# Softplus tail made sequence by sequence in the recurrence of a selective scan

## What was changed

The first block now also replaces v by max(v, 0) on VectorE, after |v| is made. The second block makes exp and log of the tail one sequence at a time: for sequence 0 before the recurrence, behind the high part, and for sequence b + 1 among the units of sequence b (exp at unit 4, log at unit 6). GpSimd adds the tail to DELTA (unit 9). ScalarE's table set is named by hand at the start of the block, and the large passes on ScalarE and VectorE are gone.

```diff
+                    def positive(b):
+                        seq = slice(b * SEQ, b * SEQ + SEQ)
+                        dve.wait_ge(abs_done, b + 1)
+                        nc.vector.tensor_scalar(DELTA[:, :, seq], DELTA[:, :, seq], 0.0, None, ALU.max).then_inc(positive_done, 1)
...
                             absolute(b - 2)
+                        if b >= 3:
+                            positive(b - 3)
                     absolute(SEQS - 2)
+                    positive(SEQS - 3)
                     absolute(SEQS - 1)
+                    positive(SEQS - 2)
+                    positive(SEQS - 1)
...
-                        act.wait_ge(sp_done, SP_AT[g][b // 8])
+                        act.wait_ge(sp_done, b + 1)
...
-                    for g, hf in ORDER:
-                        nc.scalar.activation(tail[:, g, piece(hf)], tail[:, g, piece(hf)], ACT.Exp, scale=-1.0).then_inc(exp_done, 1)
+                    def tail_exp(b):
+                        seq = slice(b * SEQ, b * SEQ + SEQ)
+                        nc.scalar.activation(tail[:, :, seq], tail[:, :, seq], ACT.Exp, scale=-1.0).then_inc(exp_done, 1)
+
+                    def tail_log(b):
+                        seq = slice(b * SEQ, b * SEQ + SEQ)
+                        act.wait_ge(exp_done, b + 1)
+                        nc.scalar.activation(tail[:, :, seq], tail[:, :, seq], ACT.Ln, bias=1.0).then_inc(ln_ready, 1)
+
+                    act.preload_act_table_set("natural_log_exp_and_others")
+                    high_part(0)
+                    tail_exp(0)
                     nc.scalar.activation(A[:, :, :], A[:, :, :], ACT.Exp).then_inc(a_ready, 1)
-                    high_part(0)
-                    for i, (g, hf) in enumerate(ORDER):
-                        act.wait_ge(exp_done, i + 1)
-                        nc.scalar.activation(tail[:, g, piece(hf)], tail[:, g, piece(hf)], ACT.Ln, bias=1.0).then_inc(ln_ready, 1)
+                    tail_log(0)
...
-                        if k % PER == 1 and k // PER + 1 < SEQS:
-                            high_part(k // PER + 1)
+                        b, at = divmod(k, PER)
+                        if at == 1 and b + 1 < SEQS:
+                            high_part(b + 1)
+                        if at == 4 and b + 1 < SEQS:
+                            tail_exp(b + 1)
+                        if at == 6 and b + 1 < SEQS:
+                            tail_log(b + 1)
...
-                    for i, (g, hf) in enumerate(ORDER):
-                        dve.wait_ge(ln_ready, i + 1)
-                        at = piece(hf)
-                        nc.vector.scalar_tensor_tensor(out=DELTA[:, g, at], in0=DELTA[:, g, at], scalar=0.0, in1=tail[:, g, at],
-                                                       op0=ALU.max, op1=ALU.add).then_inc(sp_done, 1)
...
+                    def add_tail(b):
+                        seq = slice(b * SEQ, b * SEQ + SEQ)
+                        pool.wait_ge(ln_ready, b + 1)
+                        nc.gpsimd.tensor_tensor(DELTA[:, :, seq], DELTA[:, :, seq], tail[:, :, seq], ALU.add).then_inc(sp_done, 1)
+
                     low_parts(0)
+                    add_tail(0)
                     step_input(0, 0)
...
+                        if at == 9 and b + 1 < SEQS:
+                            add_tail(b + 1)
```

More of the change, by code:

```diff
@@ L198, in selective_scan @@
             normed, turned, xnt_ready, projected = sem("normed"), sem("turned"), sem("xnt_ready"), sem("projected")
-            uc_ready, z_ready, raw_made, raw_ready, abs_done = (
-                sem(s) for s in ("uc_ready", "z_ready", "raw_made", "raw_ready", "abs_done"))
+            uc_ready, z_ready, raw_made, raw_ready, abs_done, positive_done = (
+                sem(s) for s in ("uc_ready", "z_ready", "raw_made", "raw_ready", "abs_done", "positive_done"))
             with nc.Block() as block:
@@ L309, in _ @@
                             absolute(b - 2)
+                        if b >= 3:
+                            positive(b - 3)
                     absolute(SEQS - 2)
+                    positive(SEQS - 3)
                     absolute(SEQS - 1)
+                    positive(SEQS - 2)
+                    positive(SEQS - 1)
                     dve.wait_ge(placed, TERMS + 3 * G)
-                    dve.wait_ge(abs_done, SEQS)
+                    dve.wait_ge(positive_done, SEQS)
                 @block.tensor
@@ L415, in selective_scan @@
             RING = 3
-            PIECE = TOK // 2
             parts = [isb(f"T{s}", [P, G * SEQ], BF16) for s in range(TERMS)]
@@ L436, in selective_scan @@
             ROWS_IN = 16 * 4 * TERMS
[L438 to L442, removed]
             with nc.Block() as block:
@@ L631, in step_input @@
                     def step_input(b, g):
-                        pool.wait_ge(sp_done, SP_AT[g][b // 8])
+                        pool.wait_ge(sp_done, b + 1)
                         need(pool, dBu_done, PER * (b - 1) + CH * g + CH)
```

## The computation

```python
uc = silu(conv(u))                                  # per head: (B, L, Di)
dt, Bm, Cm = split(einsum('hbld,hed->hble', uc, x_proj_w))
delta = jax.nn.softplus(einsum('hblr,hdr->hbld', dt, dt_proj_w) + dt_proj_b)
A = -jnp.exp(A_log)
def step(h, inp):
    d, b, c, uu = inp
    dA = jnp.exp(d[..., None] * A[:, None, :, :])
    h = dA * h + (d * uu)[..., None] * b[:, :, None, :]
    y = jnp.sum(h * c[:, :, None, :], axis=-1)
    return (h, y)
y = scan(step) + uc * D
out = einsum(y * silu(z), out_proj_w)
```

## The kernel as it stood

| what | value |
|---|---|
| time, median of 3 runs | 4567.06 us (4564.09 to 4567.58) |
| the profiled execution's own time / its span | 4563.17 us / 4561.4 us |
| PE busy | 4151.4 us (91%) |
| DVE busy | 3686.5 us (81%) |
| ACT busy | 3310.8 us (73%) |
| POOL busy | 2579.3 us (57%) |
| DVE busy between 230 and 580 us (inside the recurrence) | 346.23 of 350 us |
| ACT busy between 230 and 580 us | 262.77 of 350 us |

### One profiled run, no edit

The page is one execution under the profiler, slowest core; times in us unless marked ns, Lnnn a source line. Parts: engine busy times, 40 slices in busy tenths (PEclk is TensorE's granted clock), DMA queues, the critical chain, the costliest instruction groups (busy, mean ns, idle before and its releaser), DMA issues. The chain is left out here.

```text
span 4561.4 us, 146871 instructions
## 1 busy us (share of the span) xinstructions
PE 4151.4 (91%) x58830; PEld 3056.0 (67%) x58830; DVE 3686.5 (81%) x7146; ACT 3310.8 (73%) x6164; POOL 2579.3 (57%) x3075
## 2 busy tenths in 40 slices
PE   6888877899499998999999999999989999999996
PEld 4666655677267776777767777777767777677775
DVE  4999966566488887888878888888878888888884
ACT  5777722455378887888878887788878888788885
POOL 1777733111266665666656666666656666566662
PEclk8999978899799999999999999999999999999997
DMA  1000010433111111211111111111111111111111
GB/s 28 15 15 15 11 23 6 58 56 55 51 51 35 42 34 48 52 34 35 42 48 44 43 35 45 45 43 42 34 47 48 38 35 43 47 35 43 33 39 53
DMA packets 188693, 176.18 MB, mean 39 GB/s; under 512 B 130927, under 2 KB 171128, under 8 KB 177144
## 3 DMA queue, kind: packets, MB, share of 16 engines
q1 hardware_dynamic: 184952, 166.45, 15.6%
q10 hardware_dynamic: 3072, 0.40, 0.1%
HBM read 23.82 MB, written 4.20 MB: 6 GB/s over the span
## 5 line engine op out<-in xcount | busy, mean ns | idle before, releaser
L2297 POOL TENSOR_TENSOR l_qk<-l_qk,l_t 128x512 f32<-128x512 f32 x768 | 973.3, 1273 | 563.2 <-DVE l_t L2114 562.8
L1756 PE MATMUL l_ps_w<-l_Wqkv,l_sT 128*128 128x512 f32 x2304 | 1157.3, 611 | 24.2 <-DVE l_t L2114 11.9
L2326 POOL TENSOR_TENSOR l_qk<-l_qk,l_rn 128x512 f32<-128x512 f32 x768 | 798.6, 1050 | 21.4
L1942 ACT ACTIVATE l_sq<-l_ps_w 128x512 f32<-128x512 f32 x768 | 460.6, 600 | 225.1 <-PE l_ps_w L1756 219.4
L1756 PEld LDWEIGHTS l_ps_w<-l_Wqkv,l_sT 128*128 128x128 f32 x2304 | 394.4, 191 | 254.3 <-issue 188.6
L2099 DVE TENSOR_REDUCE l_n<-l_sq 128x8 f32<-128x512 f32 x768 | 509.4, 674 | 66.7 <-ACT l_sq L1942 50.5
L1766 PE MATMUL l_ps_t<-ident,l_qk 128*128 128x128 f32 x3072 | 471.3, 276 | 10.7 <-POOL l_qk L2326 4.1
L1766 PEld LDWEIGHTS l_ps_t<-ident,l_qk 128*128 128x128 f32 x3072 | 354.8, 141 | 99.8 <-issue 78.1
L1818 PE MATMUL l_ps_o<-l_PTz,l_Vs 128*64 128x64 f32 x6144 | 404.7, 229 | 9.2 <-issue 7.9
L1818 PEld LDWEIGHTS l_ps_o<-l_PTz,l_Vs 128*64 128x64 f32 x6144 | 315.0, 138 | 128.3 <-ACT l_PTz L1983 80.9
L1818 PE MATMUL l_ps_o<-l_PTz,l_V 128*64 128x64 f32 x6144 | 386.9, 223 | 12.1 <-issue 12.1
(11 more groups left out here) (279 smaller groups left out, 9552.2 us busy)
## 6 DMA issues: line engine op xcount, KB each, us to landing
l_Vs<-l_V SPq DMA_DIRECT2D x96, 768.0 KB, 5.4
l_Vs<-l_V SPq DMA_DIRECT2D x96, 128.0 KB, 5.3
l_Wqkv<-in_w_qkv_dram SPq DMA_DIRECT2D x12, 768.0 KB, 4.8
m_stack<-m_T SPq DMA_DIRECT2D x192, 32.0 KB, 1.9
a_qs<-a_qs SPq DMA_DIRECT2D x96, 64.0 KB
a_ks<-a_ks SPq DMA_DIRECT2D x32, 192.0 KB
l_xs<-X SPq DMA_DIRECT2D x96, 64.0 KB
l_xf<-X SPq DMA_DIRECT2D x96, 64.0 KB
```

What stands on the lines that cost most here:

```text
L1756: nc.tensor.matmul(ps_w[j % 2][:, :], sT[:, t * P:t * P + P], Wqkv[:, c * CH:c * CH + CH], start=True, stop=True).then_inc(qkv_made, 1)
L1942: nc.scalar.activation(sq[c % 2][:, :], ps_w[j % 2][:, :], ACT.Square).then_inc(sq_done, 1)
L2297: nc.gpsimd.tensor_tensor(qk[:, 4 * t + c, :], qk[:, 4 * t + c, :], t2[c % 2][:, :], ALU.add).then_inc(roped, 1)
L2326: nc.gpsimd.tensor_tensor(v, v, rn[:, t, HC * c:HC * c + HC].unsqueeze(2).to_broadcast([P, HC, D]), ALU.mult).then_inc(scaled, 1)
```

## On the chip

The edit hardly moved the run time (-0.2%).

The changed kernel took 4558.91 us, median of 20 runs (4544.77 to 4566.7), against 4565.98 us for the kernel before, 20 runs beside it (4555.1 to 4582.27). The two medians are 7.1 us apart. The ratio is 0.998, 95% interval 0.9971 to 0.9989; on 4565.98 us that is 9.1 us less (5.0 to 13.2). The time lies in the forecast range; by the ratio the gain is right at the bound of 0.2%, and the interval reaches to both sides of it.

The account below looks back on a forecast made before the run. VectorE was taken to pace the recurrence (busy 346.23 of 350 us) but to wait at its start. Terms: -8.7 + 1.2 + 0.3 = -7.2 us, so about 4560 us, range 4555.5 to 4564.5.

Parts of the forecast that it names:

- the bound of 0.2%: Whole kernel: faster by over 0.2% (below 4557.9 us) chance 0.19, within 0.2% 0.77, slower 0.04.
- all three terms: First scan of the second block 8.7 us earlier, first block's end +1.2 us, stalls in the recurrence +0.3 us.
- The early chain: Second block's start: high part to first matmul on B moves up 6.6 us; first scan near 102.6, 8.7 us earlier.
- the other condition: Second block's start: neither VectorE's sums (10.52 us before) nor a table load holds back the first scan.
- The end of the first block: First block: the last two maxima on VectorE follow the last absolute value and delay the end by about 1.2 us.
- The passes in the recurrence: Recurrence: two ScalarE passes (some 0.55 us each) and GpSimd's 1.27 us sum per sequence fit gaps; 0.3 us for stalls.
- The strongest way to be slower: Recurrence: alternating exponential and logarithm reloads tables, two 1.28 us loads per sequence, +30 us, about 4590 us; held unlikely, slower 0.04.

## Review

### Why the prediction was right

The forecast was 7.2 us less, at 4560 us; the measured time was 4558.91 us, 7.1 us less by the medians and 9.1 us less by the ratio (interval 5.0 to 13.2). By the traces the scan layer gained 9.6 us: 9.29 from the begin of its second block to the first scan, 1.12 behind it, less 0.83 at the end of the first block. (The layer's last addition comes 10.30 us sooner, but in that trace ScalarE had also ended the first block 0.72 us sooner. Such shifts come between runs of unchanged code too: in a run with the same first block as before, the second block began 1.02 us sooner.) By the traces all three terms came out better than forecast: the mechanism was right but for the gain behind the first scan, which it lacked, and the sum was 2.4 us too small.

**The main cause.** Two things held the first scan back, and they ended close together. The 128x2048 passes over all tokens stood between the block's begin and the first scan, the last of them, 10.52 us of sums, on VectorE itself, which also runs the scan; the scan came right behind them, at 111.30. And the high part of B and C stood behind the large exponentials, so the first matmul on B came only at 106.58. With the 2.75 us that the changed kernel takes from that matmul to its first scan, the scan could not have come before about 109.3 even without the sums (an estimate from these rows), a gain of 2.0 us. Cutting the tail into sequences takes both away: its passes go into gaps of ScalarE and GpSimd, and the high part comes early. That the sums have to go is shown: with the early high part and the named table set alone, and the large passes kept, the first scan came 21.46 us behind the block's begin (before 22.89, changed 13.60) and the ratio was 1.0 (0.999 to 1.0009). With the tail cut up and the high part behind the passes of the first sequence it came at 14.77, ratio 0.9988 (0.9978 to 0.9997). The other side, no sums but the chain as late as before, was not run; it rests on the estimate.

**The early chain.** The chain from the high part of B and C over rest, low parts and transfers to the first matmul on B was to move up 6.6 us; it moved up 7.3, from 18.17 to 10.85 us behind the block's begin. But alone it gave no more than 1.43 us, about the price of the table load that went with it, as B then waited for the sums. The prediction had the other condition too, that neither the sums nor a table load hold the scan back any more; the gain needs both. The first scan came at 102.12, forecast near 102.6. Some of this closeness is luck: the projection's matmuls, for which the high part waits, took 1.10 us in this trace and 1.91 before. In the run with the sum on VectorE they took 2.05 us, and the first scan came 14.42 us behind the begin, 8.47 sooner than before; 8.7 was forecast.

**The end of the first block.** Forecast +1.2 us for the two maxima behind the last |v|, measured 0.83: one maximum took 0.42 us and the two overlapped to 0.76.

**The passes in the recurrence.** Forecast: hidden, with 0.3 us allowed for stalls. They were hidden: VectorE's short waits for ScalarE were 5.0 us in the changed kernel and 6.0 before, and it never waited for GpSimd behind the first scan. That it matters which engine adds is shown too: with the sum on VectorE the recurrence took 13.27 us longer, and the kernel was slower than before, ratio 1.0015 (1.0005 to 1.0024).

**What was missed.** The 1.12 us behind the first scan. They lie in its first 10 us: the fifth scan waited 1.06 us for its decay before and 0.19 after, the sixth 0.17 and nothing. Before, the late sums had made TensorE wait 2.50 us, its clock was still at 0.50 (1.2 GHz) 5 us after the first scan, and B came late; after, it waited 0.46 us and was at 1.00 (2.4 GHz) there. Both kernels with the large sums need 473.6 to 473.7 us from first scan to end, both with the tail cut up and summed on GpSimd 472.5. The link to the clock is read from the traces, not isolated.

**The strongest way to be slower.** Reloaded tables, priced at 30 us, were set aside since one set is named. With that line alone left out there were 33 loads, and 531.22 us from the first scan to the end in place of 472.48; the ratio to the kernel before was 1.0117. The mechanism was right; its price was half of the true one. In the sequence looked at, the 2.09 us stall was followed by a fall of TensorE's clock to 0.50 and a second wait of 1.16 us; the forecast had only the first.

### What to carry to other kernels

Before moving a transfer chain ahead, look at what the engine that consumes its result is doing meanwhile: with the chain alone moved, B was ready 10 us before the engine that had to scan it was free. When two things that hold a stage back end close together, taking one away gives only the small difference between them. A one-time pass over all data at a stage's start may be cut up and put into engines with slack in the stage, and which engine that is can decide the sign: the same sum was hidden on GpSimd and cost 0.88 us each on VectorE, the engine that paces this stage. When exponential and logarithm are to alternate, name a set that has both.

### What was not expected of the hardware

With table loads left to alternate, a stall of 2.1 us on VectorE came with a loss of nearly twice that, 3.9 us per sequence: TensorE, left waiting 2.42 us, ran the following stretch at a granted clock of 0.50 (1.2 GHz), its sums took 1.87 us in place of 1.03, and VectorE waited again. And a VectorE sum of two SBUF operands of 128x512 took 0.96 us beside GpSimd's product, which went from 1.27 to 1.48 us; a VectorE pass of that shape with one tile read twice took 0.68 us with GpSimd idle.
